# Loading the second convolution's weights behind the image stream, and rounding them during the first convolution

### What is the reference?

```python
def _quant_ste(x, bits):                 # per-tensor, symmetric
    n = float(2 ** (bits - 1) - 1)       # bits = 8: n = 127
    s = jnp.max(jnp.abs(x)) + 1e-12
    return jnp.round(x / s * n) / n * s
def _qconv(x, w):                        # 3x3, stride 1, padding 1
    return conv(_quant_ste(x, 8), _quant_ste(w, 8))
# x (32, 128, 56, 56), w1, w2 (128, 128, 3, 3), float32
identity = x
out = relu(batch_norm(_qconv(x, w1), gamma1, beta1))
out = batch_norm(_qconv(out, w2), gamma2, beta2)
return relu(out + identity)
```

### Which lines change?

The separate input with the core's own 16 channels of w2 is gone; the host rolls w2 so that these channels come first, and `w_own` is a view of the loaded w2. The load of w2 moves from ScalarE's queue at the start to SyncE's queue behind x. Its per-partition maximum is taken after the first image is rounded. The maximum over partitions no longer goes through TensorE (`fold`): the 128 values are stored to memory and loaded back into every partition. The rest is done by VectorE in images 8 to 11, 13 and 14 of stage B, one small step each, and by ScalarE in image 12. The load of x into slot 14 and TensorE's first warming matmuls wait only for w1.

```diff
+W2_STEPS = 8
-    w2_own = given("w2_own", (P, 9, OC))
+    w2_parts = nc.dram_tensor("w2_parts", (P,), F32, kind="Internal").ap()
-        w_own = early[:, 16 * P:16 * P + 9 * OC].rearrange("p (t o) -> p t o", t=9)
+        w_own = w2_raw.rearrange("p (t o) -> p t o", t=9)[:, :, 0:OC]
+        w2_parts_of_all = ring[:, SLOTS, UNUSED + 9 * P:UNUSED + 10 * P]
@@ SyncE
                 elif j == SLOTS - 1:
-                    sp.wait_ge(w_ready, 1 + BH)
+                    sp.wait_ge(w_ready, 1)
...
+            sp.dma_start(w2_raw, w2.rearrange("p t o -> p (t o)")).then_inc(w_loaded[1], 16)
+            sp.wait_ge(w2_part_ready, 1)
+            sp.dma_start(w2_parts.rearrange("(p n) -> p n", n=1), w_part[:, 1:2]).then_inc(w2_part_stored, 16)
+            sp.wait_ge(w2_part_stored, 16)
+            sp.dma_start(w2_parts_of_all, w2_parts.rearrange("(n p) -> n p", n=1).broadcast_to([P, P])).then_inc(w2_parts_loaded, 16)
...
             next_x(B - SLOTS - 1)
+            sp.wait_ge(w_ready, 1 + BH)
@@ TensorE
             fold(0)
-            fold(1)
-            pe.wait_ge(w_ready, 1)
-            pe.wait_ge(cleared, 1)
+            pe.wait_ge(cleared, 2)
...
-            pe.wait_ge(w_ready, 1 + BH)
+            pe.wait_ge(w_ready, 1)
...
             pe.wait_ge(edge_cleared, 2)
+            pe.wait_ge(w_ready, 1 + BH)
@@ ScalarE
-            act.dma_start(w2_raw, w2.rearrange("p t o -> p (t o)")).then_inc(w_loaded[1], 16)
-            act.dma_start(w_own, w2_own).then_inc(w_loaded[2], 16)
-            act.wait_ge(w_loaded[2], 16)
-            act.wait_ge(w_rate, 2)
-            nc.scalar.activation(w_own, w_own, ACT.Identity, bias=v("magic"),
-                                 scale=w_steps[:, 1:2]).then_inc(w_scaled, 1)
+                    elif (p, c) == (W2_STEPS + 4, 2):
+                        act.wait_ge(w_rate, 2)
+                        nc.scalar.activation(w_own, w_own, ACT.Identity, bias=v("magic"),
+                                             scale=w_steps[:, 1:2]).then_inc(w_scaled, 1)
@@ VectorE
-            w_range_of(1, w2_raw)
-            w_rate_of(1)
-            dve.wait_ge(w_scaled, 2)
-            dve.wait_ge(cleared, 2)
-            for k in range(BH):
-                round_w2(k)
+            def w2_step(n):
+                dve.wait_ge(step, links[0])
+                if n == 0:
+                    dve.wait_ge(w2_parts_loaded, 16)
+                    link_later(nc.vector.tensor_reduce(w_range[:, 1:2], w2_parts_of_all, AX.X, ALU.max))
+                elif n == 1:
+                    link_later(w_steps_of(1)[0]())
+                elif n == 2:
+                    link_later(w_steps_of(1)[1]())
+                elif n == 3:
+                    w_steps_of(1)[2]()
+                else:
+                    dve.wait_ge(w_scaled, 2)
+                    dve.wait_ge(cleared, 2)
+                    round_w2(n - 5)
...
             round_first(2)
+            w_range_of(1, w2_raw)
             for g in range(B * CH):
...
+                if c == 0 and p in range(W2_STEPS, W2_STEPS + 7) and p != W2_STEPS + 4:
+                    w2_step(p - W2_STEPS)
@@ host
-        in_maps.append({"x": x_cols, "w1": w1, "w2": w2, "w2_own": np.ascontiguousarray(w2[:, :, own]),
+        in_maps.append({"x": x_cols, "w1": w1, "w2": np.roll(w2, -core * OC, axis=2),
```

More of the change, by code:

```diff
@@ L221, in build_program @@
         out_stored = sem("out_stored")
-        w_loaded = [sem(f"w_loaded{k}") for k in range(3)]
+        w_loaded = [sem(f"w_loaded{k}") for k in range(2)]
+        w2_part_ready = sem("w2_part_ready")
+        w2_part_stored = sem("w2_part_stored")
+        w2_parts_loaded = sem("w2_parts_loaded")
         par_loaded = [sem(f"par_loaded{k}") for k in range(3)]
@@ L443, in fold @@
             def fold(k):
-                part = (w_part[:, 0:1], w_part[:, 1:2], v("x_part"), v("z_part"))[k]
-                pe.wait_ge(ident_loaded, 16 * (1 + k // 3))
+                part = (w_part[:, 0:1], v("x_part"), v("z_part"))[k]
+                pe.wait_ge(ident_loaded, 16 * (1 + k // 2))
                 pe.wait_ge(part_ready, k + 1)
@@ L461, in _ @@
                 stay_warm(count)
-            fold(2)
+            fold(1)
             stay_warm(6)
@@ L543, in _ @@
             stay_warm(5)
-            fold(3)
+            fold(2)
             stay_warm(5)
@@ L676, in w_range_of @@
                 nc.vector.tensor_reduce(w_part[:, n:n + 1], weights, AX.X, ALU.max,
-                                        apply_absolute_value=True).then_inc(part_ready, 1)
-                max_of_all(n, w_range[:, n:n + 1])
+                                        apply_absolute_value=True).then_inc((part_ready, w2_part_ready)[n], 1)
             def w_steps_of(n):
@@ L687, in _ @@
             w_range_of(0, w_raw.rearrange("p t o -> p (t o)"))
+            max_of_all(0, w_range[:, 0:1])
             dve.wait_ge(par_loaded[0], 16)
@@ L695, in _ @@
             link(nc.vector.tensor_scalar(sign_rows, sign_rows, 2.0, -1.0, ALU.mult, ALU.add))
[L696 to L702, removed]
+            add_tiny, invert, times_levels = w_steps_of(0)
+            link(add_tiny())
+            link(invert())
+            times_levels()
             def round_w2(k):
@@ L751, in _ @@
             nc.vector.tensor_reduce(v("x_part"), x_max, AX.X, ALU.max).then_inc(part_ready, 1)
-            max_of_all(2, v("x_range"))
+            max_of_all(1, v("x_range"))
             link(nc.vector.tensor_scalar(v("x_step"), v("x_range"), TINY, 1.0 / LEVELS, ALU.add, ALU.mult))
@@ L865, in _ @@
             link_later(shift_of(0, pars[:, 1:2]))
-            max_of_all(3, v("z_range"))
+            max_of_all(2, v("z_range"))
             link(nc.vector.tensor_scalar(v("z_range"), v("z_range"), 0.0, TINY, ALU.max, ALU.add))
```

### What does the profiler show before the change?

How to read it: one execution, slowest core, us unless ns; L and a number is a source line. 1 busy time by engine, 2 the same in 40 slices (tenths; PEclk the granted TensorE clock), 3 DMA queues, 4 the chain that set the end, 5 groups by cost and what they waited for, 6 DMA issues and landing times.

```text
span 594.9 us, 10888 instructions; the slowest of 8 cores (590.3 to 594.9 us)
## 1 busy us (share of the span) xinstructions
PE 397.7 (67%) x4314; PEld 304.8 (51%) x4314; DVE 508.2 (85%) x836; ACT 277.3 (47%) x382; POOL 281.4 (47%) x268
## 2 busy tenths in 40 slices
PE   0000000000499999999999999999999987888810
PEld 0000000000258778878778878778888656655510
DVE  1199997767879999999999999999999976687584
ACT  0000000000036675766657566675756476676655
POOL 4000000000048999999999999999999600000000
PEclk9999999999999999999999999999999999899965
DMA  8999999999903999999999993000000289999998
GB/s 238 319 331 327 343 340 333 334 334 330 312 9 150 262 318 340 318 328 327 317 321 322 326 312 136 1 2 1 1 2 2 44 262 319 339 338 339 332 361 307
DMA packets 18482, 148.34 MB, mean 249 GB/s; under 512 B 2176, under 2 KB 3712, under 8 KB 8064
## 3 DMA queue, kind: packets, MB, share of 16 engines
q1 hardware_dynamic: 17568, 146.26, 74.6%
q10 hardware_dynamic: 864, 1.39, 0.9%
HBM read 113.92 MB, written 33.72 MB: 248 GB/s over the span
## 4 chain that ended last, share of the span: by engine, by line
PE 64%; DMA 21%; DVE 8%; issue 3%; ACT 2%; POOL 0%; another core or an unknown queue 0%; ACTq 0%; DVEq 0%
PE psum L524 22%; DMA ring<-x 16%; PE psum L476 15%; PE psum L558 12%; PE psum L474 8%; DMA ring<-gamma_rows 4%; PE psum L506 4%; DVE ring L711 3%; ACT ring L649 2%; PE psum L512 2%; PE psum L456 2%; DVE ring L748 1%; DVE taps_and_x L917 1%; DVE q L777 0%; DVE ring L785 0%
## 5 line engine op out<-in xcount | busy, mean ns | idle before, releaser
L415 POOL TENSOR_TENSOR ring<-ring 128x392 f32<-128x392 f32 (+1 forms) x128 | 183.5, 1434 | 28.3 <-ACT ring L618 24.9
L591 ACT ACTIVATE q<-ring,numbers 128x1680 uint16<-128x1680 f32 (+1 forms) x62 | 106.4, 1717 | 123.3 <-DVE numbers L754 123.3
L524 PE MATMUL psum<-q,taps_and_x 128*128 128x196 f16 x1512 | 153.6, 249 | 0.1
L396 POOL TENSOR_TENSOR ring<-q 128x420 f16<-128x420 f16 (+1 forms) x65 | 59.9, 921 | 164.1 <-DVE q L777 164.1
L524 PEld LDWEIGHTS psum<-q,taps_and_x 128*128 128x128 f16 x1512 | 132.9, 96 | 0.3 <-DVE by_image L785 0.3
L792 DVE BATCH_NORM_STATS2 ring<-ring 128x6 f32<-128x392 f32 x252 | 129.2, 552 | 0.1
L785 DVE CUSTOM_DVE_ANT_1 ring<-psum,ring 128x784 f32<-128x784 f32 x128 | 122.4, 956 | 2.6 <-POOL ring L415 2.5
L711 DVE TENSOR_REDUCE ring<-ring 128x1 f32<-128x3136 f32 x29 | 97.9, 3416 | 18.8 <-DMA ring<-x 18.8
L613 ACT COPY ring<-psum 128x392 f32<-128x392 f32 x128 | 62.2, 486 | 102.5 <-PE psum L476 99.2
L456 PE MATMUL psum<-w_t 128*128 128x384 f16 x92 | 19.2, 353 | 113.7 <-DVE ring L748 113.2
L476 PE MATMUL psum<-u,taps_and_x 128*128 128x392 f16 x256 | 85.3, 333 | 0.2 <-DVE u L766 0.2
(11 more groups left out here) (105 smaller groups left out, 309.8 us busy)
## 6 DMA issues: line engine op xcount, KB each, us to landing
ring<-x SPq DMA_DIRECT2D x46, 1568.0 KB, 37.0
y_spill<-ring SPq DMA_DIRECT2D x17, 1568.0 KB, 14.7
ring<-y_spill SPq DMA_DIRECT2D x15, 1568.0 KB, 24.2
ring<-x SPq DMA_DIRECT2D x12, 392.0 KB, 25.3
ring<-x_own SPq DMA_DIRECT2D x3, 1568.0 KB, 37.8
out<-ring SPq DMA_DIRECT2D x12, 392.0 KB, 5.2
ring<-y_spill SPq DMA_DIRECT2D x2, 784.0 KB, 8.5
ring<-w ACTq DMA_DIRECT2D x2, 576.0 KB, 21.4
```

Source lines behind the costliest of these rows:

```text
L415: nc.gpsimd.tensor_tensor(here[:, 0:2 * rows].rearrange("p (r k) n -> p r k n", k=2), here[:, 2:4].rearrange("p (r k) n -> p r k n", r=1). ...
L524: mm = pe.matmul(bank, w1_t[:, ODD_ROW * row + 5 * k + weight, :], rows(c, row + 2 * k)[:, :, AT_COL[at_col]:AT_COL[at_col] + W2], start=( ...
L591: nc.scalar.activation(pixels(p, lo, hi), pixels_in(p, lo, hi), ACT.Identity, bias=v("raised"), scale=v("x_steps")).then_inc(q_ready, 1)
```

### How fast was the old version?

| | |
|---|---|
| median of 3 runs | 592.34 us |
| profiled execution, its own time | 596.64 us |
| span of its slowest core (4) | 594.9 us |
| spans of the 8 cores | 590.3 to 594.9 us |
| busy PE / DVE / ACT / POOL | 397.7 / 508.2 / 277.3 / 281.4 us |
| HBM read / written, per core | 113.92 / 33.72 MB |

### What happened to the run time?

New time over old: 1.0056, so slower.

| | before | after |
|---|---|---|
| median of 6 runs | 592.51 us | 596.09 us |
| lowest and highest | 592.30 to 592.82 | 594.43 to 597.04 |
| ratio of the two | | 1.0056, 95% interval 1.0041 to 1.0071 |

The change makes the kernel slower by 0.56%, 3.3 us. The profiled execution of after took 594.43 us and its slowest core 592.6 us. That is less than the span shown of before (594.9 us), but that execution took 596.64 us, 4 us above the median of before; single profiles compare the stages here, not the kernels.

A forecast was written before the change was run, and what follows sets the result against it. Up to the first convolution the stream of x was taken to bound the kernel. 592.3 us less 2.0 us for 648 KB out of that stream, all else hidden or absorbed, gave 590.3 us, range 589.3 to 592.2.

The forecast's parts named there:

- the trip through memory needs a few us, of more than thirty that it has: Storing w2's maxima and loading them back was to take a few us, with more than thirty us available.
- The way to a slower kernel that the prediction named: w2 lands late behind x's tail, or 0.3 us rounding steps stall PE: 593.6 us; any slower result had chance 0.06.
- the small rounding steps: Images 8 to 14: six new VectorE steps of 0.15 to 0.3 us each should be absorbed by the additions behind.
- the gap ahead of the first combination: VectorE waits 1.91 us for GpSimd there; the maximum over w2, about 1.35 us, was to fit in.
- The mechanism of the gain: Up to the first convolution: 648 KB leave the stream of x, at 331 GB/s, so image 28 lands 2.0 us earlier.

### Why was the prediction wrong?

**The main cause.** The kernel became slower because the store of the 128 maxima, 128 packets of 4 bytes side by side in the same 512 bytes of memory, is followed by a stop of TensorE, VectorE and ScalarE (and of GpSimd, which waits for ScalarE) in the second image of the first convolution. It lengthened that stage from 306.1 or 306.2 us on every core to 306.6 to 312.1 us, mean 309.6. With the trip through memory taken out the changed kernel ran at 0.9977 of the kernel before (0.9967 to 0.9987) and the stage took 306.1 to 306.2 us on every core; with the store put back alone, without the load, it ran at 1.0063 (1.0041 to 1.0085), that is 0.86% or 5.1 us of 596.8 us later. With the values stored 512 bytes apart instead, or 64 bytes from each partition, there was no stop on any core, and the stage took 306.1 to 306.2 us again. The trip added to the kernel before, with nothing else of the change, gave 1.0129. So the sum is -0.23% for the change without its trip, and the +0.79% that is left of the measured +0.56% for the trip.

**The step that failed: "the trip through memory needs a few us, of more than thirty that it has".** The slack was counted for the one who waits for the values, and that part was right: they are wanted in image 8, at 250.8 us, and were in place long before. But the trip was priced only by its own latency, and even that was put too low: the store landed after 6.2 to 7.5 us on the four cores where the trace has its landing, and on the other four SyncE went on only 13.4 to 14.9 us behind its issue, against 1.57 us for a store of 512 bytes from each partition at the same place; on core 1 the whole trip took 21 us.

And its cost came from what else it held up, which the sum put at nothing. In the changed kernel, on the core hit hardest, TensorE stood for 4.11 us between the 14th and the 15th of 16 matmuls with no wait between them, while VectorE and ScalarE stood for 5.42 and 5.89 us with their inputs ready; then TensorE had a granted clock of 0.57 over the next 4 us, that is mostly 1.2 GHz instead of 2.4. The stage grew by about as long as ScalarE stood: by 6.0 us on that core, by 2.0 us on one where ScalarE stood for 2.65 us, and by 9.0 us in the kernel before with the trip added, on a core where it stood for 9.56 us. So the lower clock added no more than a few tenths of a us.

**What stops the engines.** A stop in the middle of matmuls without a wait, on several engines at once, fits instructions that do not arrive. The Trainium skill states in "Runtime: NRT & Kernel Launch", section "Instruction fetch mechanics", that each engine fetches its instructions through a DMA queue of its own, in blocks of 16 KiB. The trace has such a queue. In the kernel before (core 4) its packets of 0.02 MB come in the windows 165 to 175 us and 182 to 189 us; in the changed kernel (core 1) the second comes only between 189 and 197 us, and there is none from 182 to 189 us. On core 5 of the changed kernel it comes between 188 and 190 us. The queue's row in the window 182 to 189 us of before, then in 189 to 197 us (core 1) and 188 to 190 us (core 5) of after:

```profile
q8 instruction: 1, 0.02, 1.2%
...
q8 instruction: 1, 0.02, 0.7%
...
q8 instruction: 1, 0.02, 2.8%
```

The delay doesn't prove a held-up fetch, as a stopped engine would also ask for its next block later. And on core 5 the engines went on at 183.8 to 184.0 us, at least 4 us before this packet came, so it is not this packet that they stood waiting for.

The traces do show that the stop is not one of the engines alone: the core's other DMA traffic stands with them. In the kernel with the store alone, on the core hit hardest, a store of 1568 KB of y1 was issued at 178.61 us. In the windows from 180 to 190 us (busy PE, PEld, DVE, ACT, POOL; clock, DMA share, GB/s) it moves 188 GB/s, then for 4 us not one packet begins, and the traffic comes back in the window in which TensorE goes on (187.77 us). The share of 4.60 means that packets which begin in that window last far beyond it, 9.2 us for each DMA engine. The store of y1 took 14.6 us to land. It was issued and moving before the engines stopped, so their stop is not what held it up:

```profile
180.00:182.00 2.00, 2.00 (x17) 1.30 (x15) 2.00 (x4) 2.00 (x4) 1.57 (x3) 1.00 4.60 188
182.00:184.00 2.00, 1.71 (x19) 1.55 (x18) 0.55 (x2) 0.13 (x1) 1.14 (x2) 1.00 0.00 0
184.00:186.00 2.00, 0.00 (x0) 0.00 (x0) 0.00 (x0) 0.00 (x0) 0.00 (x0) 1.00 0.00 0
186.00:188.00 2.00, 0.23 (x2) 0.21 (x2) 0.08 (x1) 0.03 (x1) 0.00 (x0) 0.62 0.13 13
188.00:190.00 2.00, 2.00 (x11) 1.35 (x10) 2.00 (x5) 1.55 (x4) 1.08 (x1) 0.50 0.47 176
...
y_spill<-ring SPq DMA_DIRECT2D x1, 1568.0 KB, 14.6
```

The same windows and the same store in the changed kernel without the trip, core 5, where it was issued at 178.99 us:

```profile
180.00:182.00 2.00, 2.00 (x19) 1.46 (x17) 2.00 (x4) 2.00 (x4) 1.57 (x2) 1.00 0.97 408
182.00:184.00 2.00, 2.00 (x22) 1.84 (x21) 2.00 (x5) 1.39 (x3) 2.00 (x4) 1.00 0.72 301
...
y_spill<-ring SPq DMA_DIRECT2D x1, 1568.0 KB, 5.3
```

So the 4-byte packets side by side hold up the core's traffic with memory, and the engines stand in the same microseconds. That they stand because their instructions come by the same way is likely, but not shown.

**It is not small packets in general.** The Trainium skill gives in "DMA: Bandwidth & Descriptors", section "Specifications", 512 bytes as the least for full rate and says that smaller transfers are read, modified and written. Stores of 64 bytes from each partition and of 4 bytes 512 bytes apart fall under that rule as well; here both landed in 1.4 us, as fast as one of 512 bytes (1.5 us), and neither caused a stop. Only the 128 values next to each other did. The size of a packet alone doesn't tell the harmful store from the harmless ones.

**The way to a slower kernel that the prediction named did not happen.** It was that w2 lands late, or that the small rounding steps are not absorbed and TensorE stalls. w2 was there in time: its maximum ran at 167.43 us and left 0.65 us of the gap ahead of the first combination. A rounding step of 0.28 us was absorbed: the addition behind it shrank from 0.85 to 0.64 us. Without the trip the stage with all the steps in it took its 306.1 to 306.2 us. The time of 593.6 us put on that case was also too low for the 596.09 us measured.

**The mechanism of the gain was right, its size is less sure.** 648 KB taken out of the stream of x were put at 2.0 us. The change without its trip gained 0.23% (0.13 to 0.33%), 1.4 us (0.8 to 2.0) at 592.5 us. How far off 2.0 us is stays open, though: the two kernels with a harmless store and no load back, timed once each on the other chip, took 590.14 and 590.19 us against 593.04 us, 2.9 us less. On the chip where this was timed, the step size of x, which ends the stage that streams x, came at 165.1, 165.8 and 165.3 us in the mean of the cores in the three kernels with the late load, and at 166.8 us in the one without: 1.0 to 1.7 us, from one execution each. The 4.6 us by which that point moved between the profile of before and that of after (166.9 to 162.3 us) are no measure of it: the profiled execution of before took 4 us more than the median, and x came at 331 GB/s on its slowest core where it came at 341 GB/s on that of after.

### What carries over to other kernels?

Don't hand a value per partition through memory as a column of 4-byte packets that lie side by side; give each one a row of its own, or store wider rows (64 and 512 bytes did no harm, and neither did 4 bytes 512 bytes apart). When a small DMA is moved to where "there is time", price not only the one who waits for it but what it can hold up, and look in the trace for stops of several engines at once, in the middle of work that waits for nothing: the releasers "issue" and "remote" name no engine there. The GB/s of the same windows then tell whether the DMA traffic stood too. Such a cost is found by adding the part alone to the kernel before: here that made it 1.29% slower, where the whole change made it 0.56% slower.

### What did the runs show of the hardware?

- 128 packets of 4 bytes into one stretch of 512 bytes of memory landed after 6.2 to 7.5 us on the four cores of the changed kernel where the trace has the landing, and on the others the queue that waited for them went on only after 13.4 to 14.9 us; into 128 stretches 512 bytes apart they landed in 1.4 us, as did 128 packets of 64 bytes one behind the other.
- 10 to 13 us behind the issue of that store TensorE, VectorE and ScalarE stood, and GpSimd waited for ScalarE: 4.1 to 5.9 us on the core hit hardest, 0.7 us of VectorE on the one hit least, and 6.55 us of TensorE and 9.56 us of ScalarE in the kernel before with the trip added.
- The core's DMA traffic stood with them: a store of 1568 KB under way landed after 14.6 us instead of 5.3, and for 4 us none of its packets began.
- After standing 4.11 us TensorE had a granted clock of 0.57 over the next 4 us. That core's stage was 6.0 us longer, about as long as ScalarE had stood (5.89 us).
